# Opening lists: VectorE takes the second batch's statistics fifteen items later, TensorE turns the small vectors as its fourth item

## The chip, the cores and the metric

The kernel runs on one core of one Trainium2 chip. The metric is device time in microseconds (us) of one launch; before the change the median of three runs is 1816.62 us (1813.64 to 1816.93).

## What is computed

Sixteen batch items of 256 tokens and 256 channels (float32) pass through two blocks. Block 0 takes a context and a conditioning vector per batch item; block 1 is a transformer layer with conditioned norms. Cut to what matters:

```python
# block 0, per batch item
nx = layer_norm(x) * gamma + beta
w = softmax((nx @ Wq) @ (ctx @ Wk).T / 16)
evidence = w @ (ctx @ Wv)
combined = concat(nx, evidence, anchor)          # anchor = cond, one row per batch item
probs = softmax(combined @ router_W + router_b)  # 3 experts
routed = sum_e probs[e] * (silu(combined @ e_w1[e] + e_b1[e]) @ e_w2[e] + e_b2[e])
g = sigmoid(silu(combined @ gate_w1 + b1) @ gate_w2 + b2)
x = x + g * (routed @ out_w + out_b)
# block 1, per batch item; nine vectors come from silu(cond) @ w_ada + b_ada
x = x + gate1 * (windowed_self_attention(ln(x) * (1 + sc1) + sh1) @ w_so + b_so)
x = x + gate2 * (top16_cross_attention(ln(x) * (1 + sc2) + sh2, ctx) @ w_co + b_co)
x = x + gate3 * swiglu(ln(x) * (1 + sc3) + sh3)
```

## The kernel before

**Work items.** All work is cut into named items such as `sc@0`, which is the item `sc` of batch item 0. Each of the five engines walks its own hand-written list of items from first to last: an opening list, a repeating body, a closing list. An engine never overtakes: an item whose semaphore has not come holds up all that stands behind it on that engine. Batch items run as a software pipeline, several in flight at once. Items that begin with `w_` are the setup, done once: they fold and transpose weights (for example `w_wqk` is the product of the query and key weights) and turn the small vectors.

**Items around the change.** `st0@b` (VectorE, L1350 to L1355) takes mean and variance of the tokens of x of batch item b: two `bn_stats`, two `bn_aggr`, one add, after x has been loaded. GpSimd's `nrm0@b` (L929, L937) makes the normalised x from it; `nrm0@1` stands on GpSimd behind `H0@0` to `H3@0`, parts of block 0's hidden layer that ScalarE makes with the biases of `w_ant`. `w_vt` transposes the small vectors (102 rows loaded by twelve little DMAs of ScalarE's queue) on TensorE (L1518) and VectorE copies them out (L1277, L1278). `w_ev_n` are pieces of the value weights folded into the first expert weights (two products of width 512 or 259 each on TensorE, one copy on VectorE, L1282). `w_halves` and `w_cond` (VectorE only, L1243 to L1249 and L1232 to L1238) make masked biases and the conditioning columns. `w_an` (TensorE, then L1293 and L1294 on VectorE) multiplies the conditioning columns with the anchor weights: it waits for `cond_ready` at 5, the last signal of VectorE's `w_cond`, and for the loads of the anchor weights. `sc@0` are the block 0 scores of batch item 0; VectorE's `nm@0` (L1359) takes their row maxima, ScalarE exponentiates them (L1084), VectorE's `p0@0` (L1363, L1366) divides by the sum, and TensorE's `PT@0` transposes the result. `w_tw2_0` (L1542) transposes the first part of the second expert weights. `w_w2_n` are copied out by L1285, `w_ant` by L1298 to L1304.

**Banks.** Setup products use four PSUM banks in turn by their place in TensorE's list, so the n-th setup item waits until the (n-4)-th has been copied out.

**Loads.** SyncE issues all loads of weights and of x in one fixed order: query and key weights, x@0, value weights, evidence rows, first expert weights, anchor rows (the last of them `router_b`), out_w, gate weights, second expert weights (into `w2`), x@1, the weights of block 1, x@2, x@3. ScalarE issues the small vectors, then the context of batch items 0 and 1, and that of item 2 behind `evT@0`.

The lists decide that VectorE before the change has `st0@1` as its fourth item, ahead of `w_halves`, `w_ev_2`, `w_ev_1`, `w_cond` and `nm@0`. Every matrix product goes through one helper at L1508.

Of the kernel before, what the change touches and what calls it, by code (L numbers as in the profile page):

```python
# [119 lines left out]
    "",  # L120
]
PE_OPENING = [
# [76 lines left out]
]  # L199
DVE_OPENING = [  # L200
# [1632 lines left out]
```

## Time and profile before

| | before |
|---|---|
| median of three runs | 1816.62 us (1813.64 to 1816.93) |
| the profiled execution: its own time | 1816.0 us |
| its span, first to last instruction | 1812.9 us |
| TensorE busy (matmul) | 1757.9 us, 97% |
| VectorE busy | 1382.0 us, 76% |
| ScalarE busy | 1110.1 us, 61% |
| GpSimd busy | 1334.2 us, 74% |
| mean granted TensorE clock | 0.995 |
| DMA, mean over the span | 24 GB/s |

All items run on engines named PE (TensorE matmul), PEld (its weight loads), DVE (VectorE), ACT (ScalarE), POOL (GpSimd) and SP (SyncE, the queue that issues most DMAs). Between span and time lie 3.1 us of launch. The granted clock is TensorE's: 1.00 is 2.4 GHz, 0.50 is 1.2 GHz.

### The profile page before, as it was taken

The numbers are of one execution on the slowest core, as the hardware profiler recorded it, in microseconds if no ns is written. First come the engines' busy times: TensorE is split into PE (matmuls) and PEld (weight loads), VectorE is DVE, ScalarE is ACT, GpSimd is POOL, SyncE is SP. The second block draws the span as 40 slices with busy tenths as digits, with TensorE's granted clock in tenths as the row PEclk, the third lists the DMA queues.
The fourth block names the chain that finished last, engine by engine and source line by source line (L and its number), as shares of the span: only waits on it lengthen the run. The fifth ranks groups of instructions, "written<-read, shape, count | busy, mean of one in ns | idle before, by whom it ended". The sixth has DMA issues, their size and how long they took to land. (4 is left out here: it accounts for less than half of the span.)

```text
span 1812.9 us, 37444 instructions
## 1 busy us (share of the span) xinstructions
PE 1757.9 (97%) x12163; PEld 1452.1 (80%) x12163; DVE 1382.0 (76%) x4920; ACT 1110.1 (61%) x3292; POOL 1334.2 (74%) x1117
## 2 busy tenths in 40 slices
PE   5999999999999999999999999999999999999887
PEld 3878887888888888888888888888888888877666
DVE  2233798787878788787878878787787878899993
ACT  1335767666766666666666666666576666667542
POOL 0344898878777877878787787878688778878881
PEclk8999999999999999999999999999999999999999
DMA  9010100000000000000000000000000000000000
GB/s 323 13 30 22 57 13 7 19 2 26 12 22 13 25 11 7 24 14 22 13 25 10 7 24 14 22 13 25 10 7 22 15 22 7 7 17 20 7 13 15
DMA packets 39754, 44.18 MB, mean 24 GB/s; under 512 B 4915, under 2 KB 35417, under 8 KB 39305
## 3 DMA queue, kind: packets, MB, share of 16 engines
q1 hardware_dynamic: 35030, 37.54, 6.8%
q10 hardware_dynamic: 4531, 4.25, 0.8%
q8 instruction: 99, 1.62, 0.4%
q14 instruction: 94, 0.77, 0.1%
HBM read 37.48 MB, written 4.29 MB: 23 GB/s over the span
## 5 line engine op out<-in xcount | busy, mean ns | idle before, releaser
L949 POOL TENSOR_SCALAR work<-work 128x512 f32<-128x512 f32 x256 | 391.9, 1531 | 105.7 <-DVE work L1458 88.2
L953 POOL TENSOR_TENSOR work<-work 128x512 f32<-128x512 f32 x256 | 327.3, 1279 | 109.5 <-ACT work L1191 91.6
L1508 PE MATMUL bank<-work,w 128*128 128x256 f32 x1792 | 405.9, 380 | 0.4 <-ACT work L1043 0.4
L1508 PEld LDWEIGHTS bank<-work,w 128*128 128x128 f32 x1792 | 334.9, 190 | 45.6 <-issue 2.2
L1508 PE MATMUL bank<-work 128*32 128x128 f32 (+4 forms) x4308 | 289.6, 343 | 15.3 <-issue 10.8
L1191 ACT ACTIVATE work<-bank,nmc 128x256 f32<-128x256 f32 x512 | 217.5, 487 | 85.9 <-DVE work L1451 74.4
L1508 PE MATMUL bank<-work,wm 128*128 128x256 f32 x1072 | 247.7, 381 | 4.2 <-ACT work L1131 2.6
L1443 DVE MAX8 work<-bank 128x8 f32<-128x256 f32 x512 | 192.6, 417 | 70.2 <-PE bank L1508 70.2
L1508 PEld LDWEIGHTS bank<-work 128*32 128x32 f32 (+2 forms) x4308 | 173.5, 131 | 90.0 <-issue 69.2
L1680 PE MATMUL bank<-ident,work 128*128 128x128 f32 x1536 | 219.1, 274 | 11.9 <-POOL work L953 4.7
L1508 PEld LDWEIGHTS bank<-work,wm 128*128 128x128 f32 x1072 | 199.4, 191 | 32.4 <-issue 3.7
L1680 PEld LDWEIGHTS bank<-ident,work 128*128 128x128 f32 x1536 | 180.7, 141 | 52.4 <-issue 22.5
L997 POOL TENSOR_TENSOR work<-work 128x512 f32<-128x512 f32 x112 | 144.9, 1294 | 91.6 <-ACT work L1115 90.9
L1164 ACT ACTIVATE work<-bank,nms 128x128 f32<-128x128 f32 x512 | 181.3, 377 | 49.9 <-issue 21.3
L1451 DVE MATCH_REPLACE8 work<-work,bank 128x256 f32<-128x256 f32 x512 | 211.1, 412 | 0.0
L1197 ACT ACTIVATE work<-bank 128x512 f32<-128x512 f32 x256 | 154.7, 608 | 82.4 <-PE bank L1680 70.1
L1458 DVE MATCH_REPLACE8 work<-work 128x256 f32<-128x256 f32 x512 | 205.1, 407 | 0.0
L1455 DVE MAX8 work<-work 128x8 f32<-128x256 f32 x512 | 189.7, 411 | 0.0
L1508 PE MATMUL bank<-w,work 128*128 128x256 f32 x768 | 174.0, 380 | 0.4 <-ACT work L1197 0.4
L937 POOL TENSOR_SCALAR work<-res,mv,rstd 128x256 f32<-128x256 f32 x128 | 158.4, 1244 | 11.4 <-POOL rstd L929 10.1
L1113 ACT ACTIVATE work<-bank,hid_bias 128x256 f32<-128x256 f32 x224 | 107.6, 480 | 89.8 <-PE bank L1508 82.6
L1508 PEld LDWEIGHTS bank<-w,work 128*128 128x128 f32 x768 | 143.4, 190 | 19.8 <-ACT work L1197 1.2
(168 smaller groups left out, 2846.3 us busy)
## 6 DMA issues: line engine op xcount, KB each, us to landing
bias_row<-gate_rows SPq DMA_DIRECT2D x48, 128.0 KB, 2.9
gate_row<-gate_rows SPq DMA_DIRECT2D x48, 128.0 KB, 2.9
ctx_in<-in_ctx_dram ACTq DMA_DIRECT2D x15, 256.0 KB, 2.8
work<-in_L_xcond_e_w_dram SPq DMA_DIRECT2D x6, 512.0 KB, 6.4
w<-in_L_xcond_e_w_dram SPq DMA_DIRECT2D x6, 512.0 KB, 9.0
wm<-in_L_xcond_w_m_dram SPq DMA_DIRECT2D x6, 512.0 KB, 5.8
work<-in_L_xcond_w_ada_dram SPq DMA_DIRECT2D x1, 2304.0 KB, 10.5
res<-in_x_dram SPq DMA_DIRECT2D x16, 128.0 KB, 2.1
```

The lines of the kernel that those rows point to most:

```text
L937: g.tensor_scalar(dst[:, t, :], x_[:, t, :], mv[:, k, t, 0:1], rstd[:, k, t, :], ALU.subtract, ALU.mult)\
L949: g.tensor_scalar(s2[:, k % 2, :], s2[:, k % 2, :], 0.5 * REPLACED, None, ALU.is_le).then_inc(mask_ready.sem, 1)
L953: g.tensor_tensor(e, e, s2[:, k % 2, :], ALU.mult).then_inc(p2_ready.sem, 1)
L1164: A(es1[:, g % 2, n * P:(n + 1) * P], score_bank("S1", g, b)[:, n * P:(n + 1) * P], ACT.Exp, bias=nms[:, g % 2, n:n + 1], accum_out=ssum1[ ...
L1191: A(es2[:, turn % 3, u * T:(u + 1) * T], score_bank("S2", g, b)[:, u * T:(u + 1) * T], ACT.Exp, bias=nmc[:, t, h + u, :]).then_inc(exp2_re ...
L1197: A(et2[:, g % 4, :], dense_bank(name.upper(), b)[:, :], ACT.Copy).then_inc(et2_ready.sem, 1)
L1443: v.max(m8[:, t, h + u, 0:8], S[:, u * T:(u + 1) * T]).then_inc(top.sem, 1)
L1451: v.match_replace(w[:, u * T:(u + 1) * T], m8[:, t, h + u, 0:8], S[:, u * T:(u + 1) * T], REPLACED)\
L1455: v.max(m8[:, t, h + u, 8:16], w[:, u * T:(u + 1) * T]).then_inc(top.sem, 1)
L1458: v.match_replace(w[:, u * T:(u + 1) * T], m8[:, t, h + u, 8:16], w[:, u * T:(u + 1) * T], REPLACED)\
L1508: return nc.tensor.matmul(out_, lhsT, rhs, start=(k == 0), stop=(k == n - 1))
L1680: last = nc.tensor.transpose(bank[:, u * P:(u + 1) * P], src[:, u * P:(u + 1) * P], ident[:, :])
```

## The change

Two items change their place in two opening lists; no instruction is added, removed or altered. On VectorE `st0@1` moves from the fourth place to the place behind `w_w2_1`, past fifteen items. On TensorE `w_vt`, the first item, becomes the fourth, behind `w_tk`, `w_tq` and `ctxT@0`. Bank numbers of the first setup items change with it: `w_tk` and `w_tq` take the first two banks, `w_vt` the third.

```diff
 PE_OPENING = [
-    "w_vt w_tk w_tq ctxT@0 w_tv w_wqk nxT@0 w_ev_5 w_ev_1 kp@0 w_ev_2 w_ev_0",
+    "w_tk w_tq ctxT@0 w_vt w_tv w_wqk nxT@0 w_ev_5 w_ev_1 kp@0 w_ev_2 w_ev_0",
...
 DVE_OPENING = [
-    "st0@0 w_vt w_ev_5 st0@1 w_halves w_ev_2 w_ev_1 w_cond nm@0 p0@0 w_ev_0 w_an",
-    "w_ev_3 w_ev_4 w_ev_7 w_gate2 w_ev_6 w_w2_0 w_w2_1 w_ant w_eb2_0 w_eb2_1 w_rout w_rows",
+    "st0@0 w_vt w_ev_5 w_halves w_ev_2 w_ev_1 w_cond nm@0 p0@0 w_ev_0 w_an w_ev_3",
+    "w_ev_4 w_ev_7 w_gate2 w_ev_6 w_w2_0 w_w2_1 st0@1 w_ant w_eb2_0 w_eb2_1 w_rout w_rows",
```

## Rows read from the trace of the kernel before

**Rows 1.** The page: busy time of each engine.

```profile
PE 1757.9 (97%) x12163; PEld 1452.1 (80%) x12163; DVE 1382.0 (76%) x4920; ACT 1110.1 (61%) x3292; POOL 1334.2 (74%) x1117
```

**Rows 2.** Table by stages: stretch, length, busy PE to POOL, PEclk, DMA share, GB/s.

```profile
0.00:28.00 28.00, 17.61 (x61) 12.05 (x61) 2.25 (x8) 5.78 (x10) 4.35 (x14) 1.00 0.94 309
...
28.00:38.20 10.20, 0.02 (x3) 0.05 (x5) 4.40 (x22) 0.00 (x0) 0.00 (x0) 0.57 1.06 358
...
38.20:44.30 6.10, 6.10 (x21) 2.03 (x22) 2.69 (x7) 1.02 (x4) 0.00 (x0) 0.59 1.07 345
...
44.30:121.50 77.20, 77.20 (x399) 64.07 (x398) 23.72 (x66) 21.73 (x53) 24.40 (x20) 1.00 0.05 15
...
600.00:1000.00 400.00, 400.00 (x2840) 336.41 (x2839) 323.17 (x1150) 260.13 (x772) 314.75 (x262) 1.00 0.06 17
...
42.00:44.00 2.00, 2.00 (x4) 0.91 (x5) 0.72 (x2) 0.00 (x0) 0.00 (x0) 0.71 1.05 375
```

**Rows 3.** Timeline of VectorE: start, duration, line, operation, count, idle before.

```profile
18.83 0.69 DVE L1282 COPY w<-bank 128x512 f32<-128x512 f32 x1 [9.49 <-PE bank L1508]
...
33.70 0.75 DVE L1350 BATCH_NORM_STATS2 st<-res 128x6 f32<-128x256 f32 x2 [14.18 <-DMA res<-in_x_dram]
...
34.79 0.16 DVE L1243 TENSOR_REDUCE half_mask<-head_mask 128x2 f32<-128x8 f32 x1
...
35.72 1.28 DVE L1282 COPY w<-bank 128x512 f32<-128x512 f32 x2
...
36.92 0.55 DVE L1232 COPY work<-work 128x768 f32<-128x768 f32 x1
...
37.99 0.68 DVE L1359 TENSOR_REDUCE nm<-bank 128x2 f32<-128x512 f32 x1
...
39.96 0.62 DVE L1366 TENSOR_SCALAR work<-work,r 128x256 f32<-128x256 f32 x2
...
58.30 0.69 DVE L1285 TENSOR_SCALAR w<-bank 128x512 f32<-128x512 f32 x1 [1.48 <-PE bank L1508]
...
60.41 0.53 DVE L1298 TENSOR_TENSOR hid_bias<-bank,work 128x64 f32<-128x64 f32 x3 [1.42 <-PE bank L1568]
```

**Rows 4.** Timeline of TensorE matmuls, same columns.

```profile
8.44 0.40 PE L1518 MATMUL bank<-ident,work 102*128 102x102 f32 x1 [8.44 <-DMA work<-in_cond_dram]
...
8.63 1.92 PE L1524 MATMUL bank<-ident,wm 128*128 128x128 f32 x8
...
11.90 1.11 PE L1600 MATMUL bank<-ident,ctx_in 128*128 128x128 f32 x4 [1.35 <-DMA ctx_in<-in_ctx_dram]
...
13.66 2.98 PE L1508 MATMUL bank<-wm 128*128 128x256 f32 x8
...
20.35 1.89 PE L1508 MATMUL bank<-work,wqk 128*128 128x256 f32 x8
...
22.07 5.33 PE L1508 MATMUL bank<-work 128*128 128x512 f32 x16
...
38.18 6.23 PE L1508 MATMUL bank<-work 128*32 128x512 f32 x20 [10.79 <-issue]
...
44.25 0.60 PE L1600 MATMUL bank<-ident,work 128*128 128x128 f32 x4
...
48.16 0.60 PE L1542 MATMUL bank<-ident,w 128*128 128x128 f32 x4
```

**Rows 5.** Groups by form, TensorE, 108.5 to 110.2 us.

```profile
L1508 PE MATMUL bank<-work 128*32 128x512 f32 x12 | 1.9, 598 | 0.0
```

**Rows 6.** DMA issues and landings: timeline rows, then queue and tile answers.

```profile
16.71 1.17 SPq L874 DMA_DIRECT2D work<-in_L_xcond_router_b_dram  x1
...
20.61 3.73 SPq L874 DMA_DIRECT2D w<-in_L_xcond_e_w_dram  x3
...
w<-in_L_xcond_e_w_dram SPq DMA_DIRECT2D x1, 512.0 KB, 9.4
...
DMA to landing us min/median/max: 4.5/9.2/11.0
```

## Prediction

> **What bounds the kernel now.** I read the page's busy times first: TensorE's matmuls fill 97% of the span [rows 1]. An average says nothing of one stage, so the next view is the table by stages [rows 2]. TensorE is busy 77.20 of 77.20 us from 44.3 to 121.5 and 400.00 of 400.00 us from 600 to 1000. The one stage that stands out is 28 to 38.2 us: TensorE 0.02 us busy of 10.20, ScalarE and GpSimd 0.00, VectorE 4.40. TensorE is the bound, and it is empty there.
>
> What it waits for is told by the two timelines together. TensorE ends `sc@0` at 22.07 + 5.33 = 27.40 us and starts `w_an` at 38.18, with 10.79 us idle before it [rows 4]. The view names "issue", that is, it has no releaser; the code has two candidates, `w_cond` and the anchor loads. VectorE ends `w_ev_5` at 18.83 + 0.69 = 19.52 and idles 14.18 us for the load of x@1, which lands at 33.70. Then come `st0@1`, `w_halves`, two copies (35.72), `w_cond` (36.92) and `nm@0` (37.99) [rows 3]. So `w_cond` ends just before 38.0, and `w_an` starts 0.2 us later: the head of VectorE's list, not work, holds TensorE. `nm@0` and ScalarE's exponentials are held by the same wait.
>
> There is a second cost. With TensorE empty the granted clock falls: its mean is 0.57 in the empty stage and 0.59 in the 6.1 us behind it, and 0.71 in 42 to 44 us [rows 2], so it rose back to 1.00 at about 43.2 us: TensorE restarts at 1.2 GHz and works so for 5.0 us.
>
> **The change part by part.**
>
> *VectorE, `st0@1` taken away from the fourth place.* VectorE goes on at 19.5 us with `w_halves`, 0.9 us (34.79 to 35.72), done by 20.5. `w_ev_2` then waits for TensorE: `w_ev_2`, `w_ev_0` and `sc@0` are the 16 instructions from 22.07 to 27.40 [rows 4], of which `w_ev_2` is the first third by columns, so it is written at about 23.9 (24.1 with the 0.2 us below). The two copies take 1.2 us (35.72 to 36.92) and `w_cond` 1.07 (36.92 to 37.99) [rows 3]: `w_cond` is done at about 26.4, before TensorE needs it at 27.6. What is late next at `w_an` is then TensorE itself, unless the anchor loads are (below). Worth: 38.18 − 27.40 = **10.78 us**.
>
> *The clock.* TensorE then has no gap, and no other row of the opening shows the clock falling. The 6.1 us behind it hold, at a mean clock of 0.59 [rows 2], 6.07 × 0.59 = 3.6 us of work at 2.4 GHz. Checked from the other side: twelve 128x512 instructions of the same 32-column form as `w_an`'s take 1.9 us at full clock, at 108.5 us [rows 5], and the last four of the stretch, the 128x512 of `w_ev_4`, take 4 × 0.43 = 1.7 us, as eight of half that width take 22.07 − 20.35 = 1.72 us from start to start [rows 4]; sum 3.6. Taken: 6.07 − 3.55 = **2.5 us**. If the clock were low there all the same, this term would be 0.
>
> *`PT@0`, next on TensorE.* It needs `p0@0`, whose chain from the start of `nm@0` to its end took 39.96 + 0.62 − 37.99 = 2.6 us [rows 3]. Now `nm@0` starts when `sc@0` is written, at 27.7, so p0 is ready at 30.3; TensorE reaches `PT@0` at 27.6 + 3.55 = 31.1. Margin 0.8 us, cost 0.
>
> *`st0@1` in its new place.* Its five instructions take 34.79 − 33.70 = 1.1 us. VectorE ends `w_w2_1` at 58.30 + 0.69 = 58.99 and has 1.42 us idle before `w_ant` at 60.41 [rows 3]: it fits by 0.3 us, and x@1 (landed 33.70) is there by the shifted time of 46. Behind it on VectorE stands `w_ant`, for which ScalarE's first hidden products wait. Without the cover it would cost VectorE 1.1 us, and TensorE only what exceeds its four banks; taken 0. Its user, GpSimd's `nrm0@1`, stands behind `H0@0` to `H3@0` on GpSimd, which need the result of `w_ant`: it cannot start before `st0@1` is long done, so 0.
>
> *TensorE, `w_vt` moved.* In the old list it waited until 8.44 us for the small vectors and the next item started 0.19 us later; then TensorE waited 1.35 us for the context, which starts `ctxT@0` at 11.90 [rows 4]. `w_tk` and `w_tq` can now run before 8 us, into time that the context load covers, so nothing is won. `w_vt` now stands behind `ctxT@0`, on TensorE's path: **+0.2 us**. Those who need it come late enough: VectorE's copy at some 13.3 us stands well before `w_ev_5` at 18.83, ScalarE's first use (`nxT@0`) comes behind `w_wqk` (13.66 + 2.98), and `w_ev_1`, which now waits for its bank, comes later still.
>
> *The first rise of the clock.* The table says 1.00 there, but the durations do not: four 128x128 transposes take 1.11 us at 11.90 and 0.60 at 44.25, and eight 128x256 instructions take 2.98 us at 13.66 and 1.89 at 20.35 [rows 4]. From 13.66 to 20.35 TensorE takes 6.7 us for eight 128x256, four 128x128 and eight 128x512 instructions, which are 1.7 + 0.4 + 3.4 = 5.6 us at full rate; the 1.1 us over are 2.2 us at half rate, so the clock rose at about 15.9 us, 4.0 us after TensorE's steady work began at 11.90, with 2.1 us of work from 8.44 on before it. In the other case, with nothing before it, it took 5.0 us (38.18 to 43.2). The change moves most of that earlier work further ahead. Bounds: 0 and 1.0 us more at half clock, that is 0 to +0.5 us. I take 0, as the clock's last steady stretch before the rise starts at the same 11.90.
>
> *Loads that are now wanted earlier.* Their rate and order do not change. `w_an` wants the anchor rows at 27.6: their last load is issued at 16.71; loads into that working buffer took 4.5 to 11.0 us, median 9.2 [rows 6], so 21.2 to 27.7, most likely 25.9. Cost 0, bound +0.1. `w_tw2_0` (48.16 before) wants the second expert weights at 48.16 − 13.1 = 35.0; they are issued from 20.61 to 24.34 and the last took 9.4 us [rows 6]: 33.7 at the latest. Margin 1.3 us. All other bulk loads are through by about 48 us (DMA share 1.07 up to 44.3, 0.05 after) [rows 2] and serve items behind `H5@0`, more than 30 us later. ScalarE's load of context 2 goes out some 13 us earlier and meets them on the same DMA engines; its reader comes dozens of items later.
>
> The Trainium skill, "DMA: Bandwidth & Descriptors", section "Queues, rings and completion order", says that completion is not first in, first out per issuing engine. It speaks against reading the margins from loads issued later; should the anchor rows be the slowest of their buffer, the sum would be 0.1 us smaller, and by the median it stays.
>
> *What carries it to the end.* From 44.3 us on TensorE is full, and each item depends only on other items of the lists; the x, context and row loads of the body are issued behind items too. No clock time other than the opening loads anchors anything, so I take the body and the closing as moved rigidly.
>
> **Sum.** −10.78 − 2.5 + 0.2 = −13.1 us. The profiled execution takes 1816.0 us, so 1802.9; the median of the runs shown lies 0.6 above it, and the forecast for a median is **1803.5 us**. Its own range is 1800.5 (the lowest run, 1813.6, less 13.1) to 1806.0 (no gain of the clock).
>
> **The rivals.**
>
> *A new wait takes a part.* The emptied 10.8 us are full of thin margins: `w_cond` 1.1 us, p0 0.8, second expert weights 1.3, `st0@1` before `w_ant` 0.3. If one is missed by 3 us and the clock term is lost with the new gap (2.5), the change brings 13.1 − 5.5 = 7.6: 1809.0 us; one miss of 3 us alone gives 1806.5. For: these distances are not tested in the trace of before. Against: each is positive by its row. Chance 0.13, 1806.0 to 1813.0.
>
> *It does not do what it says.* If the anchor loads, not `w_cond`, release `w_an`, it still starts near 38 and the time stays at 1816.6, or gains only what ScalarE's earlier `sc@0` gives. The view names no releaser, which speaks for it. Against: the slowest landing in the buffer gives 27.7, ten microseconds before. Also here: a body that gives the gain back. Chance 0.05, within 0.2%.
>
> *Slower.* The clock's first rise fails because the early items now run alone, far ahead of the steady work. Each microsecond at 1.2 GHz that was at 2.4 costs half. It takes back the 13.1 us when the clock stays low 26.2 us longer, to 42.1; staying low for 34 us more (to 49.9) costs 17 and gives 1816.6 + 3.9 = 1820.5. Against: the same steady work from 11.90 raised it in 4.0 us, and the restart at 38.18 in 5.0 with nothing before. Chance 0.03.
>
> **How the numbers follow.** Forecast 0.79, part lost 0.13, nothing 0.05, slower 0.03. About 0.2% (3.6 us) is what a measurement of this kernel can tell from no change. Forecast and partial case are both faster by more: 0.92; same 0.05, slower 0.03. The range takes the forecast's own and the first 2 us of the partial case: 1800.5 to 1808.0.
>
> **What would show it.** Right: TensorE has no gap over 1 us between 12 and 60 us; `w_an` starts at 27.5 to 27.8; the granted clock stays 1.00 from 28 on; `PT@0` starts near 31.1 and `w_tw2_0` near 35.0; `st0@1` runs near 46 with no idle time for its load; `ctxT@0` still starts at 11.9 and the next items 0.2 us later than before; the span is near 1800. Wrong: a gap ahead of `w_an` that ends at a load (second rival); a gap ahead of `PT@0` or `w_tw2_0` (first rival); slow transposes after 17 us (third); or an opening ahead by 13 us and an end that is not, which would make the rigid body the step that failed.

## Result and profile after

The changed kernel takes 1802.56 us, the median of five runs (1802.34 to 1805.02), against 1816.93 (1813.64 to 1821.33) for five of the kernel before. The ratio is 0.992, with a 95% interval of 0.9904 to 0.9936: faster by 0.8%, or 11.6 to 17.4 us. The forecast was 1803.5 in 1800.5 to 1808.0. The profiled execution takes 1802.46 us with a span of 1799.8, 13.1 us under the 1812.9 of before, as the sum had it. Time less span is 3.1 us in the profiled execution of before and 2.7 in this one, and 1.7 to 3.3 in the others, so spans are compared with spans.

| | before | after |
|---|---|---|
| span of the profiled execution | 1812.9 us | 1799.8 us |
| `PT@0` starts on TensorE | 44.25 us | 31.16 us |
| from there to the end | 1768.7 us | 1768.6 us |
| TensorE busy | 1757.9 us | 1756.5 us |
| mean granted clock | 0.995 | 0.998 |

The timeline of TensorE's matmuls after (start, duration, line, form, count, idle before), the answer to [rows 4]:

```profile
4.43 1.94 PE L1524 MATMUL bank<-ident,wm 128*128 128x128 f32 x8 [4.43 <-DMA wm<-in_L_xcond_Wk_dram]
11.93 1.11 PE L1600 MATMUL bank<-ident,ctx_in 128*128 128x128 f32 x4 [5.57 <-DMA ctx_in<-in_ctx_dram]
12.84 0.38 PE L1518 MATMUL bank<-ident,work 102*128 102x102 f32 x1
13.01 1.06 PE L1524 MATMUL bank<-ident,work 128*128 128x128 f32 x4
13.86 2.94 PE L1508 MATMUL bank<-wm 128*128 128x256 f32 x8
...
20.51 1.89 PE L1508 MATMUL bank<-work,wqk 128*128 128x256 f32 x8
22.24 9.09 PE L1508 MATMUL bank<-work 128*128 128x512 f32 x36
31.16 0.60 PE L1600 MATMUL bank<-ident,work 128*128 128x128 f32 x4
...
33.35 1.89 PE L1508 MATMUL bank<-work,ctx_in 128*128 128x256 f32 x8
35.08 0.60 PE L1542 MATMUL bank<-ident,w 128*128 128x128 f32 x4
```

The gap of 10.79 us is gone: 22.24 to 31.16 is one unbroken run of 36 instructions, the 16 and the 20 that had the gap between them. `w_vt` is the single instruction at 12.84, and the next starts 0.17 us after it; by 20.51 the list is 0.16 us behind [rows 4], and at `PT@0` 13.09 us ahead. The table by stages shows the same two stretches with TensorE full and the clock at 1.00, against 0.57 and 0.59 [rows 2]:

```profile
28.00:38.20 10.20, 10.20 (x52) 6.52 (x45) 4.82 (x12) 2.70 (x7) 0.00 (x0) 1.00 1.05 357
38.20:44.30 6.10, 6.10 (x34) 5.39 (x33) 0.69 (x1) 0.60 (x1) 0.00 (x0) 1.00 1.07 350
```

VectorE's timeline answers to [rows 3]. There is no wait for a load of x behind `w_ev_5` (19.00): `w_halves` follows at once, the copies (24.16) wait for TensorE, `w_cond` (25.36) is done before `nm@0` (27.60), which itself waits only for `sc@0`. `st0@1` runs at 45.83 straight behind `w_w2_1`, and `w_ant` at 47.33 still has 0.34 us idle before it.

```profile
19.00 0.69 DVE L1282 COPY w<-bank 128x512 f32<-128x512 f32 x1 [5.29 <-PE bank L1508]
19.60 0.15 DVE L1243 TENSOR_REDUCE half_mask<-head_mask 128x2 f32<-128x8 f32 x1
...
24.16 1.29 DVE L1282 COPY w<-bank 128x512 f32<-128x512 f32 x2 [3.54 <-PE bank L1508]
25.36 0.55 DVE L1232 COPY work<-work 128x768 f32<-128x768 f32 x1
...
27.60 0.69 DVE L1359 TENSOR_REDUCE nm<-bank 128x2 f32<-128x512 f32 x1 [1.08 <-PE bank L1508]
...
29.58 0.62 DVE L1366 TENSOR_SCALAR work<-work,r 128x256 f32<-128x256 f32 x2
...
45.22 0.69 DVE L1285 TENSOR_SCALAR w<-bank 128x512 f32<-128x512 f32 x1 [1.48 <-PE bank L1508]
45.83 0.74 DVE L1350 BATCH_NORM_STATS2 st<-res 128x6 f32<-128x256 f32 x2
...
47.33 0.54 DVE L1298 TENSOR_TENSOR hid_bias<-bank,work 128x64 f32<-128x64 f32 x3 [0.34 <-PE bank L1568]
```

### The profile page after: what moved, and what is told of

It is laid out like the page before. It is cut to its first block and busy times, and to the rows that moved or that the text cites. A ratio compares the mean times of both kernels' runs of the same rounds, so it can differ in the third digit from the quotient of the medians.

```text
span 1799.8 us, 37444 instructions
## 1 busy us (share of the span) xinstructions
PE 1756.5 (98%) x12163; PEld 1455.0 (81%) x12163; DVE 1381.2 (77%) x4920; ACT 1110.0 (62%) x3292; POOL 1334.4 (74%) x1117
```

## Experiments

### Each half alone

`e1_vector_alone` is the changed kernel with TensorE's list of before:

```diff
-    "w_tk w_tq ctxT@0 w_vt w_tv w_wqk nxT@0 ...
+    "w_vt w_tk w_tq ctxT@0 w_tv w_wqk nxT@0 ...
```

> Only VectorE's half of the change; TensorE's list is that of before, with the small vectors first. My theory, that the head of VectorE's list held TensorE and that the moved transpose costs TensorE 0.2 us: w_an starts at 27.4 and PT@0 at about 31.0 us, the granted clock stays 1.00, the span is 1799.6 and the time 1802.4. Rival, that TensorE's half is needed for the gain (its bank order or the earlier w_tk): a gap of some microseconds stays ahead of w_an or PT@0, and the time lies between 1804 and 1816.

Measured: 1802.96 us (1802.28 to 1805.26, five runs), ratio 0.9923 (0.9908 to 0.9938); `PT@0` at 31.66 us, span 1800.3. VectorE's half has the whole gain. The 0.2 us for `w_vt` cannot be read from these times. Here `ctxT@0` itself starts later (12.58 instead of 11.93), because this run's small vectors and context landed later:

```profile
10.05 0.40 PE L1518 MATMUL bank<-ident,work 102*128 102x102 f32 x1 [10.05 <-DMA work<-in_cond_dram]
...
12.58 1.12 PE L1600 MATMUL bank<-ident,ctx_in 128*128 128x128 f32 x4 [0.42 <-DMA ctx_in<-in_ctx_dram]
...
22.73 9.09 PE L1508 MATMUL bank<-work 128*128 128x512 f32 x36
31.66 0.60 PE L1600 MATMUL bank<-ident,work 128*128 128x128 f32 x4
```

From `ctxT@0` to `PT@0` it takes 31.66 − 12.58 = 19.08 us, in the changed kernel 31.16 − 11.93 = 19.23. The difference of 0.15 us stands at `w_vt` itself, whose successor starts 0.17 us after it in the changed kernel (12.84 to 13.01).

`e2_tensor_alone` is the kernel before with TensorE's list of the changed one (the diff above the other way round, on the old file).

> Only TensorE's half; VectorE keeps st0@1 as its fourth item. My theory: w_an still starts at 38.2 us, after w_cond, since VectorE waits for x@1 until 33.7; nothing is won and the 0.2 us fall into the gap: time 1816.6, PT@0 at 44.25. Rival, that the earlier w_tk or the later w_vt itself wins something: PT@0 earlier than 44.0 and a time under 1815.

Measured: 1817.01 us (1813.60 to 1820.07, ten runs) against 1816.91, ratio 0.9999 (0.9989 to 1.0009). No gain. The gap stays, as the timeline shows, and `PT@0` starts at 44.53 instead of 44.25, since the clock came back later in this run. It reads 0.52 in 42 to 44 us, against 0.71 [rows 2].

```profile
4.47 1.94 PE L1524 MATMUL bank<-ident,wm 128*128 128x128 f32 x8 [4.47 <-DMA wm<-in_L_xcond_Wk_dram]
11.86 1.11 PE L1600 MATMUL bank<-ident,ctx_in 128*128 128x128 f32 x4 [5.45 <-DMA ctx_in<-in_ctx_dram]
...
37.98 6.72 PE L1508 MATMUL bank<-work 128*32 128x512 f32 x20 [10.13 <-issue]
44.53 0.60 PE L1600 MATMUL bank<-ident,work 128*128 128x128 f32 x4
```

### The clock's share

`e3_gap_filled` keeps VectorE's old order, and so the wait, but keeps TensorE busy in it; the results of the extra products are overwritten by `w_an`:

```diff
                 if name == "w_an":
+                    for i in range(12):
+                        mm(bank[:, 0:2 * C], ident[:, :], wqk[:, :, :].rearrange("p c n -> p (c n)"), 0, 1)
                     pe.wait_ge(cond_ready, 5)
```

> The kernel before, with 12 more products of 512 columns ahead of w_an on TensorE (12 x 0.86 = 10.3 us of work whose result is overwritten), so that the wait is the same but TensorE is busy through it. It measures the clock's share by itself. My theory: w_an starts at 38.2 us as before, the granted clock stays 1.00, PT@0 starts at 38.2 + 3.5 = 41.7 instead of 44.25, and the time falls by 2.5 us to 1814.3. Rival, that the slow stretch behind the gap was not the clock's doing (banks or copies of VectorE): PT@0 stays at 44.2 and the time at 1816.8. If the extra work outlasts the wait, w_an starts later by as much.

TensorE's timeline of this kernel:

```profile
26.54 10.46 PE L1508 MATMUL bank<-wqk,ident 128*128 128x512 f32 x24
38.11 3.83 PE L1508 MATMUL bank<-work 128*32 128x512 f32 x20 [1.11 <-DVE work L1238]
41.78 0.60 PE L1602 MATMUL bank<-ident,work 128*128 128x128 f32 x4
```

The 24 extra instructions from 26.54 fill all but 1.11 us of the wait. `w_an` is released at 38.11 by VectorE's L1238, the last instruction of `w_cond`, and this time the view names it: the releaser that was only inferred in the prediction. And with a TensorE that was busy until then, the same 20 instructions take 41.78 − 38.11 = 3.67 us instead of 6.07 [rows 4]: the clock's share is 2.4 us in the opening.

The median of the whole time did not show it. It is 1817.26 us (1812.22 to 1818.73, twelve runs), ratio 0.9992 (0.9982 to 1.0002), where 1814.3 was expected. The twelve runs fall into two groups: five from 1812.22 to 1814.31 with a mean clock of 0.998 or 0.999, seven from 1817.23 to 1818.73 with 0.993 or 0.994. Their mean is 1815.8, that of 46 runs of the kernel before 1817.2. The fall in the opening alone lowers the mean clock of before by 0.004 (10.2 × 0.43 + 6.1 × 0.41 = 6.9 us of 1812.9 [rows 2]), so the five runs of the upper group (mean 1813.2) are to be compared with the runs of before at 0.995 and 0.996. Those are seventeen with a mean of 1815.7, that is 2.6 us more. The lower group (1817.7) is 1.7 us under the thirteen runs of before at 0.989 to 0.991 (1819.4). The groups were picked after the runs, so this agrees with the 2.4 us and does not prove them. They are shown at `PT@0`; in the median they drown in another spread, which is told below.

### How far the statistics had to move

`e4_before_maxima` puts `st0@1` behind `w_cond` only:

```diff
-    "st0@0 w_vt w_ev_5 w_halves w_ev_2 w_ev_1 w_cond nm@0 p0@0 ...
+    "st0@0 w_vt w_ev_5 w_halves w_ev_2 w_ev_1 w_cond st0@1 nm@0 p0@0 ...
```

> The changed kernel with VectorE's st0@1 straight ahead of nm@0 instead of behind w_w2_1: w_cond is free of the load, the softmax of batch item 0 is not. My theory, two paths behind the one wait: w_an starts at 27.6, but nm@0 only at 33.7 + 1.1 = 34.8, p0 is ready at 37.4 and PT@0 starts then, after a gap of 6.2 us from 31.2; if the clock falls in it, up to 2.5 us more are lost. Span 1806.0 to 1808.5, time 1808.8 to 1811.3. Rival, that w_cond alone held the opening: the time is that of the changed kernel, 1802.6.

Measured: 1813.16 us (1809.10 to 1816.33, seven runs), ratio 0.9973 (0.9961 to 0.9986); the profiled execution takes 1809.1 with a span of 1807.4, both inside what was expected, but the median is 1.9 us above the expected time. TensorE's timeline:

```profile
23.21 9.09 PE L1508 MATMUL bank<-work 128*128 128x512 f32 x36
37.39 1.09 PE L1600 MATMUL bank<-ident,work 128*128 128x128 f32 x4 [5.09 <-DVE work L1366]
38.27 3.46 PE L1508 MATMUL bank<-work 128*128 128x259 f32 x8
41.56 1.89 PE L1508 MATMUL bank<-work,ctx_in 128*128 128x256 f32 x8
```

`w_an` goes ahead, but `PT@0` waits for VectorE's L1366 (`p0@0`) until 37.39, which is what the load (33.7) and the chain behind it give. The wait of before held two paths, one through `w_cond` and one through the row maxima; freeing the first alone leaves 5.1 us of gap. The expectation had 6.2; in this run TensorE reached the wait 1.0 us later, 0.4 of it by a later context and 0.5 by a later first rise of the clock. A gap of 5 us is enough to let the clock fall: from `PT@0` to `evT@0` it takes 41.56 − 37.39 = 4.17 us, against 33.35 − 31.16 = 2.19 in the changed kernel. So the statistics have to stand behind `p0@0` at least, as long as x@1 lands at 33.6 us.

### The idle time that is left

`e5_context_first` loads context 0 ahead of the small vectors, which the moved `w_vt` allows, and moves `w_vt` once more:

```diff
-            for dst, src in vector_loads:
-                act.dma_start(dst, src).then_inc(vectors_loaded, 16)
             load_ctx(0)
+            for dst, src in vector_loads:
+                act.dma_start(dst, src).then_inc(vectors_loaded, 16)
...
-    "w_tk w_tq ctxT@0 w_vt w_tv w_wqk nxT@0 ...
+    "w_tk w_tq ctxT@0 w_tv w_wqk w_vt nxT@0 ...
```

> The changed kernel, with the load of context 0 issued ahead of the twelve loads of small vectors on ScalarE's queue, and TensorE's w_vt behind w_wqk. It aims at the idle time that is left, 5.6 us ahead of ctxT@0 at 11.9. My theory: context 0, now issued at 0.8 us, lands by about 5, ctxT@0 follows w_tq at about 6.4 and w_tv follows the value weights at about 8; the run of items behind starts up to 3 us earlier, the clock rises earlier with it, and the second expert weights, which land by 33.5, become the next wait at w_tw2_0 (35.1 in the changed kernel). So 1.3 to 1.6 us are won, and the time is 1801.1. Rival, that the evidence rows, issued from 4.3 to 7.7 us, are what w_ev_5 at 17.1 would wait for: 0 to 0.5 us won, 1802.4, with a gap ahead of w_ev_5.

Measured: 1803.02 us (1800.17 to 1805.06, five runs), ratio 0.992 (0.9905 to 0.9935). The opening gave more than the expected 1.3 to 1.6 us, 2.0 us at `w_tw2_0` (33.09 against 35.08), but the median did not move: 1801.1 was expected. The profiled execution has a mean clock of 0.995, the changed kernel's 0.998.

```profile
8.40 1.06 PE L1600 MATMUL bank<-ident,ctx_in 128*128 128x128 f32 x4
...
13.16 0.66 PE L1600 MATMUL bank<-ident,work 128*128 128x128 f32 x4 [0.90 <-POOL work L937]
14.76 3.67 PE L1508 MATMUL bank<-work 128*128 128x512 f32 x8 [0.95 <-DMA work<-in_L_xcond_router_W_dram]
...
28.92 0.60 PE L1600 MATMUL bank<-ident,work 128*128 128x128 f32 x4
...
33.09 0.63 PE L1542 MATMUL bank<-ident,w 128*128 128x128 f32 x4
```

The next waits stand in it: GpSimd's norm of batch item 0 ahead of `nxT@0` (0.90 us) and the evidence rows ahead of `w_ev_5` (0.95 us). So the rival had a wait right, but not its size. The earlier context also had a price. The key weights and x@0 landed later: TensorE's first item starts at 6.67 us instead of 4.43 (6.05 in `e7_context_and_end`, which has the same order), and VectorE's statistics of batch item 0 at 8.52 instead of 5.94.

### Where the runs differ

`e6_end_filled` is the changed kernel with two extra products in one wait near the end; `e7_context_and_end` is `e5_context_first` with the same edit.

```diff
+                        if (name, b) == ("T2_9", B - 1):
+                            for i in range(2):
+                                mm(bank[:, :], ident[:, :], wqk[:, :, :].rearrange("p c n -> p (c n)"), 0, 1)
                         pe.wait_ge(p2_ready.sem, p2_ready.at(b, g + 1))
```

> The changed kernel with two more products of 512 columns (2 x 0.86 = 1.7 us, overwritten) ahead of the transposes T2_9 of the last batch item, inside the 1.88 us for which TensorE waits there for GpSimd. In the changed kernel's trace the granted clock falls at 1736.4 us, behind that wait and the next, and stays at half to 1743. My theory, that the spread of the runs (1802.3 to 1805.0) is the clock falling behind short waits late in the body, in some executions at one wait and in some at another: with this wait filled the clock stays 1.00 from 1730 to 1745 in the trace, and some 1.7 us are won if the fall does not come at a later wait instead; median between 1800.7 and 1803. Rival, that the slow stretch has another cause: the clock falls at the same place and the time stays 1802.6 or is longer by the extra work.

> The kernel with the context first (w_tw2_0 at 33.1 instead of 35.1 us) and the same filled wait. My theory: both add, 2.0 us from the opening in every run and up to 1.7 at the end in those whose clock would fall there; median 1799.5 to 1801.5, the fastest of the kernels. Rival, that the body takes back what the opening wins: median 1802 to 1803.

Measured: `e6_end_filled` 1804.26 us (1801.41 to 1808.22, six runs), ratio 0.9932 (0.9919 to 0.9945); `e7_context_and_end` 1800.80 (1798.71 to 1802.87, four runs), ratio 0.9911 (0.9898 to 0.9924).

The tables of windows near the end (stretch, length, PE busy, clock after PE's count) of the changed kernel, first:

```profile
1734.00:1744.00 10.00, 9.17 (x57) 0.66 0.00 0
1744.00:1754.00 10.00, 9.58 (x75) 1.00 0.01 2
```

and of `e6_end_filled`:

```profile
1704.00:1714.00 10.00, 9.68 (x35) 0.66 0.04 13
1734.00:1744.00 10.00, 8.62 (x67) 1.00 0.00 0
1744.00:1754.00 10.00, 8.11 (x58) 0.83 0.01 2
```

In the changed kernel the clock falls behind the 1.88 us wait at 1734.16 and the 0.67 us wait after it, as its TensorE timeline shows:

```profile
1734.16 0.63 PE L1680 MATMUL bank<-ident,work 128*128 128x128 f32 x4 [1.88 <-POOL work L953]
1735.46 1.20 PE L1508 MATMUL bank<-work 128*32 128x128 f32 x32 [0.67 <-DVE work L1492]
1736.59 0.48 PE L1785 MATMUL bank<-ident,work 128*128 128x128 f32 x1
1736.99 3.79 PE L1508 MATMUL bank<-work 32*128 32x512 f32 x8
```

With the first one filled it stays at 1.00 in that stretch and falls behind a later wait, 0.83 in 1744 to 1754; `e7_context_and_end` shows the same. The 0.66 in 1704 to 1714 lies ahead of the filled wait, so the edit did not make it: `e5_context_first`, which fills nothing, has 0.69 there. The 1.7 us were not won, and the median of `e6_end_filled` is above the expected range. The last wait for ScalarE ahead of the edit splits the two traces, first the changed kernel, then `e6_end_filled`:

```profile
1726.51 3.69 PE L1508 MATMUL bank<-work,wm 128*128 128x256 f32 x16 [1.30 <-ACT work L1131]
```

```profile
1727.95 3.69 PE L1508 MATMUL bank<-work,wm 128*128 128x256 f32 x16 [1.29 <-ACT work L1131]
```

From `PT@0` to it TensorE takes 1726.51 − 31.16 = 1695.35 us in the changed kernel and 1727.95 − 30.48 = 1697.47 in `e6_end_filled`. From it to the end it takes 73.3 and 73.4 us, though the changed kernel has the longer fall of the clock in this stretch. So what of the fall was saved brought nothing. That VectorE sets the pace there is argued, not tested: it is busy 9.44 and 9.89 us of 10 in the two windows of the changed kernel, and five of TensorE's last eight waits name it. What makes `e6_end_filled` longer in this trace lies ahead of its edit. `e5_context_first` lost what its opening had won ahead of the same wait: from `PT@0` to it, it takes 1697.70 us. In all nine traces the way to this wait is 1695.3 to 1698.8 us long, and in six of them 73.3 or 73.4 us are left behind it (72.7, 74.0 and 74.7 in the others).

Far ahead, where TensorE is full, a fall counts. The longest wait of the early body is 2.23 us for VectorE's L1397. It is in every trace. In the kernel before (at 303.33) the clock stays 1.00 behind it; in `e2_tensor_alone` the four transposes behind it take 1.12 us instead of 0.66:

```profile
303.33 0.66 PE L1680 MATMUL bank<-ident,work 128*128 128x128 f32 x4 [2.23 <-DVE work L1397]
```

```profile
303.62 1.12 PE L1680 MATMUL bank<-ident,work 128*128 128x128 f32 x4 [2.23 <-DVE work L1397]
```

It fell there in `e3_gap_filled` too, where sixteen 128x256 instructions behind it take 5.08 us instead of 3.62:

```profile
302.01 5.08 PE L1508 MATMUL bank<-work,w 128*128 128x256 f32 x16
```

At TensorE's wait for L1492 near 1638 us these two traces are 1.4 and 1.6 us further from their `PT@0` than the kernel before.

The spread of the runs goes with the clock. In the 46 runs of the kernel before that were taken beside the experiments the mean span is 1813.8 us in the fourteen with a mean clock of 0.995, and 1816.9 in the nine with 0.991. The two groups of `e3_gap_filled` differ in the same thing. Only the profiled executions show where the clock fell, so for the rest of the runs the cause is argued from their mean clock.

Of the versions with the context first, all nine runs (`e5` and `e7`) have a mean of 1801.7 us; the sixteen runs of the changed kernel, `e1` and `e6` have 1803.7. The difference of 2.0 us, give or take 1.6 by the scatter of these runs, agrees with the 2.0 us of the opening. `e7_context_and_end` has the lowest median of all kernels, 1800.80. With four runs, and a spread of 4 us in them, that it beats the changed kernel's 1802.56 is likely, not shown.

## Why the prediction was right

The forecast was 1803.5 and 1802.56 was measured. The two large terms, the gap and the clock behind it, came as forecast and for the reason given; two of the small steps held partly by luck.

- **The gap, 10.78 us.** From the start of `w_ev_2` to `PT@0` it took 44.25 − 22.07 = 22.18 us and now 31.16 − 22.24 = 8.92: 13.26 us less for gap and clock together, where 13.3 was predicted. That `w_cond` releases `w_an`, which the trace of before did not say, is named in the trace of `e3_gap_filled`.
- **The clock, 2.5 us.** 2.4 us, by `e3_gap_filled` at `PT@0`. The expectation for its whole time (1814.3) missed: the median was 1817.26.
- **`w_vt`, +0.2 us.** 0.17 us in the trace, nothing that the times can show.
- **The margins.** All held. p0: it was ready at 29.58 + 0.62 = 30.2 (30.3 predicted), `PT@0` at 31.16. `w_ant`: 0.34 us idle are left (0.3 predicted). Anchor rows: the prediction had them most likely at 25.9 us and at the latest at 27.7. In `e7_context_and_end` TensorE goes from `sc@0` (written at 24.65, where `nm@0` starts) to `w_an` without a wait, so in that run they had landed by then. Second expert weights: `e7_context_and_end`, which wants them earlier, waits for them until 32.73, 1.0 us under the bound of 33.7, as this row of TensorE's timeline shows:

```profile
32.73 0.63 PE L1542 MATMUL bank<-ident,w 128*128 128x128 f32 x4 [0.44 <-DMA w<-in_L_xcond_e_w_dram]
```

- **The first rise of the clock.** It was taken at 0, and came out at 0 partly by luck. From `w_wqk` to `kp@0` it takes 20.51 − 13.86 = 6.65 us, before 6.69. But the same stretch takes 6.14 us in `e6_end_filled`, 7.01 in `e2_tensor_alone` and 7.19 in `e4_before_maxima`, all with the new TensorE list, and 6.66 and 6.37 in `e1_vector_alone` and `e3_gap_filled`, with the old one. So the rise comes up to half a microsecond earlier or later from one execution to the next, as much as the whole bound of +0.5 us. A failed rise, on which the slower rival stood, is in none of these traces.
- **The rigid body.** From `PT@0` to the end it takes 1768.7 us before and 1768.6 after. The lead is 1748.49 − 1735.46 = 13.03 us at the 0.67 us wait for L1492 and 1785.35 − 1772.23 = 13.12 at the 1.26 us wait for ScalarE's L1131 behind it, so the body carried it. That the agreement is this close is partly chance: in other executions the same stretch is up to 4.2 us longer (`e2_tensor_alone`: 1817.4 − 44.53 = 1772.9).

What the prediction lacked is this spread of the body. It took 1813.64 to 1816.93 for the scatter of a measurement and let it lie; its view of the clock ended with the opening. The measured medians differ by 14.4 us and the spans of the profiles by 13.1; the 1.3 us between them are within the interval and say nothing of a further gain. Of the rivals, none came. `e2_tensor_alone` and `e4_before_maxima` show what two of them would have looked like, a gap that stays and a gap that moves on, though each has another cause than the rival named: VectorE's list and not the loads.

## What to carry to other kernels

An engine with a fixed order that waits early for something needed late stops all who depend on the items behind it: compare each item's landing time with its user's, and put it just ahead of that user, in a place where its engine idles anyway. Count every path through the wait before moving it by the least: here the place behind `w_cond` was enough for `w_an`, not for `p0@0`. Here a gap of TensorE cost its length, 10.8 us, and 2.4 us more for the work at half the clock behind it. Where the last microseconds are compared, look at the mean clock of each run first, since waits of about 2 us drop the clock in some executions and not in others. Such a fall counts where TensorE is full; in the closing stretch of this kernel, with VectorE busy 9.4 to 9.9 of 10 us, filling the wait ahead of one won nothing.

## What the runs showed of the hardware

- TensorE's clock fell behind a wait of 2.23 us (near 303 us in `e2_tensor_alone` and `e3_gap_filled`), with TensorE busy on both sides; in the other seven traces, whose code is the same there, it did not. The Trainium skill ("TensorE: Matmul & The Clock Gate", section "HAM oscillation — how this bites in real kernels") warns of longer gaps than these; the traces here decide, and short ones count as well.
- The clock of 1.00 that the table by stages shows up to 28 us is not what the engine had from the start. Four 128x128 transposes took 1.11 us at 11.93 and 0.60 at 31.16, in the changed kernel too.
- Loads that are issued in the same order landed at different times from one execution to the next: the small vectors 1.6 us apart (TensorE's first item at 8.44 in the kernel before, at 10.05 in `e1_vector_alone`), the context 1.1 us apart (`ctxT@0` at 11.52 in `e3_gap_filled`, at 12.58 in `e1_vector_alone`). That is more than some margins of this opening.
